# Attention maxima one and a half pairs ahead, and interleaved value blocks in the recurrent layer

## The chip, the cores and the metric

The kernel is one program on one core of one Trainium2 chip. The time is that of one execution on the device in microseconds; the numbers shown are the median of several runs and what one profiled execution left behind. TensorE (PE) multiplies, VectorE (DVE), ScalarE (ACT) and GpSimd (POOL) work on tiles in SBUF and PSUM, and SyncE (SP) issues most of the DMAs. Each engine takes its own instructions in the order in which they were written, and the engines wait for each other at semaphores alone.

## The reference

Token embeddings of 8 sequences of 1024 tokens, width 128, pass four layers, each with a residual. Cut to what matters here:

```
h = weight[tokens]                                          # 8 x 1024 x 128
h = h + rwkv(layernorm(h))        # time mix with a scan over 1024 steps, then
                                  #   kk = square(relu(fk @ Fk.T));  kv = kk @ Fv.T
                                  #   x + sigmoid(fr @ Fr.T) * kv
h = h + nibble_ffn(layernorm(h))  # arithmetic on marked tokens
h = h + fractal(layernorm(h))     # attention, 8 heads of 16, up to 5 levels deep:
    def fractal(x, depth):
        scores = einsum(q, k) * 128 ** -0.5
        attn = softmax(scores);   out = attn @ v
        entropy = mean(-sum(attn * log(attn)) / log(1024))
        if depth < 4: return out + (entropy < 0.8) * fractal(out, depth + 1)
h = h + experts(layernorm(h))     # 64 experts, 2 per token, capacity 256
```

All of it is float32. The softmax is exact in its maxima: each row's largest score is subtracted before the exponential, and the entropy that gates the next level comes from the same sums. With these inputs two levels of the attention run.

## The kernel before

The stages follow each other in one program: `stage_rwkv` (0 to about 526 us of the trace), `stage_attention` (two levels, 526 to 1686 and 1686 to 2830), `stage_route`, `stage_experts`, `stage_combine`. Only the first two are touched.

**Recurrent layer.** A software pipeline over the 8 sequences. In each step an engine does the front half of sequence f (embedding, norm, time mix, the scans), the back half of b = f - 1 (channel mix with its hidden and value blocks) and the end of e = f - 2 (nibble layer and the norm ahead of the attention). The order within a step is written out by hand for every engine, in the functions `step`. VectorE's pieces are `front_norm`, `front_args` (the scan `s_pp`), `back_mix` (which makes `s_fk`), `front_wkv` (the longest piece, up to `s_y`), `back_gate` (`s_rk`, which waits for the value blocks, `kv_done`), `emb_stats`, `front_out`, `back_nibble` and `end_attention`. TensorE does four hidden blocks (`hidden_block`, L493), each squared and rectified by ScalarE (`squared_relu`), the shifted product of the gate, and then four value blocks of four matmuls each. GpSimd makes the reciprocal deviations with power operations (`rstd_emb`, two of them for the embedding, since two norms follow each other) and one sum (`ACC`, L246) at the end of the step.

**Attention.** A level goes through 32 slots: a slot s is a pair of heads p = s mod 4 of a sequence b = s div 4. The steps of a slot are i = 0 to 15. In each step TensorE multiplies the scores of the next step (`scores_T`, L1352, into `s_scoreT`), a unit of plain scores for the maxima of a later pair (`unit`, L1314, into `s_score`), and the values (`products`, L1359). ScalarE makes the exponentials (L1241). VectorE reduces each unit to group maxima (`reduce_unit`, L995, into `s_mg`). In slot s the units are those of pair s + 2, and a prologue does those of pairs 0 and 1 whole.

Once a pair's 16 units are reduced, its maxima go this way: `join_groups` (VectorE, L1002 and L1004) joins them to `s_mx`, at i = 1 of the slot before the pair's own; GpSimd then takes `gaps` (L896, L899) and later `room_of`; `split_max` (VectorE, L1014 to L1021, four small operations in SBUF with a drain ahead of each) writes them as three bfloat16 parts, at i = 3; TensorE turns these (`turn_max`, L1321) into the bank `misc`, `copy_max` (L1026) takes them out at i = 8, and SyncE sends them by three DMAs to row 96 and on of `s_qa`, where the next slot's `first_scores` need them.

`misc` is one PSUM bank that all small products share. `uses_at` (L598) lists who has it at which step, and the counters `misc_full` and `misc_free` keep that order. `TM_AT` gives the steps of the projections `t0` to `t7`, which `add_bias` (L1030) takes out. The queries and keys are projected two pairs at a time in slots with p = 1 and p = 2 of the first seven sequences (`projected_at`), split by GpSimd into three parts (`split`, three operations of 128 x 1024, L861 to L865), stored to DRAM and loaded again by SyncE (`store_parts`, `load_parts`) in the layout of `s_qa` and `s_ka`. GpSimd's order in a slot is written out in its `slot` (L922).

## Time and profile before

| | us |
|---|---|
| median of 3 runs | 3380.48 (3376.95 to 3380.74) |
| the profiled execution | 3386.61 |
| its span in the trace | 3384.8 |
| PE busy | 2671.1 (79%) |
| DVE busy | 2341.4 (69%) |
| ACT busy | 1627.6 (48%) |
| POOL busy | 1260.7 (37%) |

The mean granted clock of TensorE is 0.886 of full. The profile is of one execution. A busy share is an average over stages that differ, so the page is read together with the windows of the stages. A wait in brackets behind a row of the timeline is the time in which the engine stood idle ahead of that row, and the name behind the arrow is who ended it; for queue entries that repeat (x4, x16) the row's duration is that of the whole group.

### The profile page before, as it was taken

The page shows a single profiled execution, that of the slowest core. Times are in us where ns is not written, and L with a number is a line of the kernel's source. Part 1 is how long each engine was busy: PE and PEld are TensorE (multiplying, and loading weights), DVE is VectorE, ACT ScalarE, POOL GpSimd, SP SyncE. Part 2 cuts the span into 40 slices and gives each one's busy share as a digit, 9 for nine tenths or more (in the row PEclk, how much of TensorE's full clock was granted, in tenths as well). Part 3 has the DMA queues.
Part 4 walks back from the last instruction along what each step waited for, and adds up shares of the span by engine and source line. Part 5 has one row for each costly group of instructions (what it writes and reads, how often), then busy time and mean ns, then how long its engine had stood idle before and what let it go on. Part 6 is the DMA issues. An engine that isn't in the chain of part 4 may idle for free. (4 is left out here: it accounts for less than half of the span.)

```text
span 3384.8 us, 57908 instructions
## 1 busy us (share of the span) xinstructions
PE 2671.1 (79%) x17373; PEld 1244.5 (37%) x17373; DVE 2341.4 (69%) x4505; ACT 1627.6 (48%) x2841; POOL 1260.7 (37%) x1940
## 2 busy tenths in 40 slices
PE   2767664999999999999779999999999995553461
PEld 1333321344444444444314444444444442332230
DVE  5888855777777777777367777777777762886224
ACT  2535341456565666565516565666656563331110
POOL 4344413324342433343124333333333321455562
PEclk8878785899999999999959999999999997776675
DMA  1500001011010110110010011010110100000436
GB/s 48 187 6 12 6 0 44 20 50 37 30 48 32 37 45 24 47 39 21 3 57 30 30 48 36 33 48 24 45 39 20 52 8 7 23 11 9 109 93 166
DMA packets 138047, 137.40 MB, mean 41 GB/s; under 512 B 39611, under 2 KB 104153, under 8 KB 137728
## 3 DMA queue, kind: packets, MB, share of 16 engines
q1 hardware_dynamic: 127488, 122.28, 11.2%
q0 software_dynamic: 10240, 11.25, 1.2%
q8 instruction: 154, 2.52, 0.3%
q14 instruction: 165, 1.35, 0.1%
HBM read 79.44 MB, written 63.05 MB: 42 GB/s over the span
## 5 line engine op out<-in xcount | busy, mean ns | idle before, releaser
L1241 ACT ACTIVATE s_pt<-s_scoreT 128x512 f32<-128x512 f32 x2048 | 1110.9, 596 | 760.2 <-PE s_scoreT L1352 607.6
L995 DVE TENSOR_REDUCE s_mg<-s_score 128x32 f32<-128x1024 f32 x1024 | 1242.7, 1222 | 263.7 <-PE s_score L1314 233.9
L1359 PE MATMUL s_psV<-s_pt,s_v_aug 128*64 128x512 f32 x4096 | 1070.9, 597 | 1.3 <-ACT s_oT L1225 0.9
L1314 PE MATMUL s_score<-s_ka,s_qa 96*64 96x512 bf16 x4096 | 652.6, 394 | 62.2 <-DMA s_qa<-parts_dram 38.8
L1352 PE MATMUL s_scoreT<-s_qa,s_ka 99*64 99x512 bf16 x4096 | 650.9, 384 | 49.4 <-ACT s_pt L1241 38.2
L1352 PEld LDWEIGHTS s_scoreT<-s_qa,s_ka 99*64 99x64 bf16 x4096 | 239.6, 109 | 601.5 <-ACT s_pt L1241 419.0
L896 POOL TENSOR_TENSOR s_mg<-s_mg,s_mx 128x512 f32<-128x512 f32 x64 | 67.0, 1047 | 1022.4 <-DVE s_mx L1002 1022.4
L1359 PEld LDWEIGHTS s_psV<-s_pt,s_v_aug 128*64 128x64 f32 x4096 | 301.7, 136 | 175.1 <-ACT s_oT L1225 22.3
L1314 PEld LDWEIGHTS s_score<-s_ka,s_qa 96*64 96x64 bf16 x4096 | 247.1, 111 | 278.1 <-DVE s_mg L995 74.5
L1614 POOL DMA_INDIRECT slot_x<-s_rows,s_slot_b x128 | 127.9, 999 | 118.7 <-DVE s_slot_b L1732 79.4
L1927 POOL DMA_INDIRECT pair_y<-s_ye,s_xe x128 | 125.1, 977 | 72.5 <-issue 37.3
L889 POOL TENSOR_TENSOR s_mg<-s_mg 128x256 f32<-128x256 f32 (+4 forms) x320 | 126.1, 394 | 69.7 <-issue 17.9
L861 POOL TENSOR_TENSOR s_parts<-s_qk,s_parts 128x1024 bf16<-128x1024 f32 x32 | 68.0, 2126 | 156.1 <-ACT s_parts L1221 156.1
L889 POOL TENSOR_TENSOR s_sq<-s_sq 128x256 f32<-128x256 f32 (+3 forms) x256 | 109.7, 429 | 38.1 <-issue 2.6
L1982 DVE TENSOR_TENSOR s_gT<-s_sg,s_psH 128x256 f32<-128x256 f32 x32 | 13.5, 421 | 155.3 <-ACT s_sg L1972 155.3
L1295 PE MATMUL s_misc<-s_w_tm,s_xT 128*64 128x384 f32 x512 | 113.0, 523 | 6.3 <-DVE s_qkv L1030 4.7
L994 DVE TENSOR_REDUCE s_all_low<-s_score 128x1 f32<-128x32 f32 x64 | 12.2, 191 | 150.0 <-PE s_score L1314 150.0
L1030 DVE TENSOR_TENSOR s_qkv<-s_misc,s_b_tm 128x384 f32<-128x384 f32 x128 | 71.1, 555 | 64.6 <-PE s_misc L1295 64.3
L1370 PEld LDWEIGHTS s_misc<-ident,s_oT 128*64 128x64 f32 x2048 | 86.0, 140 | 77.0 <-issue 77.0
L1941 PE MATMUL s_psX<-ident,s_xe 128*128 128x128 f32 x128 | 27.4, 353 | 100.4 <-DMA s_w<-in_w 100.4
L490 PE MATMUL s_psB<-s_fk,s_w_fk 128*128 128x512 f32 x128 | 75.7, 743 | 39.0 <-DVE s_fk L364 22.6
L485 PE MATMUL s_psF<-ident,s_den 128*128 128x128 f32 x64 | 15.7, 427 | 102.8 <-DVE s_den L297 102.8
(267 smaller groups left out, 3353.6 us busy)
## 6 DMA issues: line engine op xcount, KB each, us to landing
parts_dram<-s_parts SPq DMA_DIRECT2D x32, 768.0 KB, 3.3
s_ka<-parts_dram SPq DMA_DIRECT2D x128, 96.0 KB
s_qa<-parts_dram SPq DMA_DIRECT2D x128, 96.0 KB
slot_x<-s_empty SPq DMA_DIRECT2D x16, 516.0 KB, 7.0
s_xe<-slot_x SPq DMA_DIRECT2D x32, 258.0 KB, 2.8
pair_y<-s_empty SPq DMA_DIRECT2D x16, 512.0 KB, 7.0
s_ka<-parts_dram SPq DMA_DIRECT2D x128, 64.0 KB
s_qa<-parts_dram SPq DMA_DIRECT2D x128, 64.0 KB
```

Source lines behind the costliest of these rows:

```text
L490: last = pe.matmul(dst[:, bass.ts(h, HALF)], w, src[:, bass.ts(h, HALF)], start=start, stop=stop)
L889: pool.tensor_tensor(tile[:, :, 0:width], tile[:, :, 0:width], tile[:, :, width:2 * width], ALU.add)
L995: dve.tensor_reduce(mg[s % 2][:, i, :], score[:, i % 2, :, :].rearrange("p b n -> p (b n)").rearrange("p (g n) -> p g n", g=GROUPS), AX.X, ...
L1030: dve.tensor_tensor(qkv[:, j, :], misc[:, 0:3 * D], b_tm[:, :], ALU.add).then_inc(misc_free, 1)
L1241: act.activation(pt[:, h, i % 2, :], scoreT[:, h, :], ACT.Exp, scale=SCALE).then_inc(exp_done, 1)
L1295: last = pe.matmul(misc[c * TILE:(c + 1) * TILE, 0:3 * D], xT[:, bass.ts(2 * j + c, TILE)], w_tm[:, :], start=True, stop=True)
L1314: last = pe.matmul(score[c * TILE:(c + 1) * TILE, i % 2, half, :], qa[r][0:KROWS, h, bass.ts(2 * t + c, TILE)], ka[r][0:KROWS, h, bass.ts( ...
L1352: last = pe.matmul(scoreT[c * TILE:(c + 1) * TILE, h, :], ka[p][:, h, bass.ts(2 * t + c, TILE)], qa[p][:, h, bass.ts(th, HALF)], start=Tru ...
L1359: last = pe.matmul(psV[h * VW:(h + 1) * VW, :], v_aug[p][:, t, h, :], pt[:, h, i % 2, :], start=(t == 0), stop=(t == TPB - 1))
L1370: last = pe.matmul(misc[c * TILE:(c + 1) * TILE, j * 2 * OW:(j + 1) * 2 * OW], oT[:, th, bass.ts(2 * j + c, TILE)], used, start=True, stop ...
L1614: pool.indirect_dma_start(out=slot_x, out_offset=bass.IndirectOffsetOnAxis(ap=slot_b[:, k, j:j + 1], axis=0), in_=rows[k][:, j, :], in_off ...
L1927: pool.indirect_dma_start(out=pair_y, out_offset=bass.IndirectOffsetOnAxis(ap=xe[r][:, u, D:ROW].bitcast(I32), axis=0), in_=ye[r][:, u, :] ...
```

## The change

In the attention the units of the maxima run one and a half pairs ahead of the exponentials and no longer two: in slot s the first eight steps do units 8 to 15 of pair s + 1, the last eight do units 0 to 7 of pair s + 2 (`unit_at`). The prologue does 8 units of pair 1. `join_groups` moves to i = 7, `split_max` to i = 8, the use `m` of `misc` from i = 8 to i = 10, `o0` from 10 to 12, `t1` from 13 to 11 and `t2` from 14 to 13, `raise_gaps` from 4 to 12, `row_sums` of the first half from 12 to 14, `join_keys` from 14 to 15. GpSimd's order in a slot is written anew.

In the recurrent layer the value blocks stand between the hidden blocks and go to the bank `F1`, not `B0`; the nibble piece moves from the end of a step to the beginning of the next one, the norm for the attention behind it; the embedding's statistics stand ahead of `back_gate`; the sum `ACC` of GpSimd moves to the beginning of the step; and one power operation of 16 columns replaces two of 8, which needs one more small operation of VectorE for the second variance.

```
-                    pool.tensor_tensor(r[:, :], veps[LN_EMB][:, :], exponent[:, :], ALU.pow)
+                    pool.tensor_tensor(rs_emb[:, :, :].rearrange("p a t -> p (a t)"),
+                                       veps_emb[:, :, :].rearrange("p a t -> p (a t)"), exponent[:, :], ALU.pow)
...
+                    if e is not None:
+                        rstd(LN_NIB, e + 1)
...
+                    if b is not None:
+
+                        pool.drain()
+                        pool.tensor_tensor(emb_x2, emb_kept, x2, ALU.add).then_inc(sum_ready, 1)
...
                     if e is not None:
-                        end_attention(e)
+                        back_nibble(e)
                     if b is not None:
                         back_norm(b)
+                    if e is not None:
+                        end_attention(e)
...
                     if f is not None:
                         front_wkv(f)
+                        if emb_next:
+                            emb_stats(f + 1)
                     if b is not None:
                         back_gate(b)
...
-                        for j in range(HID // P):
-                            hidden_block(j, b)
+                        hidden_block(0, b)
+                        hidden_block(1, b)
+                        if f is not None:
+                            pe.wait_ge(gate_ready, f + 1)
+                        for j in range(2):
+                            hidden_block(j + 2, b)
+                            value_block(j, b)
                         pe.wait_ge(relu_out, 4 * b + 3)
                         shifted(B1, TO_FR, hB).then_inc(fr_done, 1)
+                        value_block(2, b)
                         pe.wait_ge(relu_out, 4 * b + 4)
...
+                        value_block(3, b).then_inc(kv_done, 1)
...
-TM_AT = {1: {9: 0, 13: 1, 14: 2, 15: 3}, 2: {9: 4, 13: 5}, 3: {4: 6, 6: 7}}
+TM_AT = {1: {9: 0, 11: 1, 13: 2, 15: 3}, 2: {9: 4, 13: 5}, 3: {4: 6, 6: 7}}
+AHEAD = STEPS // 2
+
+
+def unit_at(s, i):
+
+
+    pair, j = (s + 1, i + AHEAD) if i < AHEAD else (s + 2, i - AHEAD)
+    return (pair, j) if pair < SLOTS else None
...
-    if s < SLOTS - 1 and i == 8:
+    if s < SLOTS - 1 and i == 10:
         uses += ["m"]
...
-                    if with_max(s):
-                        gaps(s + 1, level)
...
+                    if s > 0:
+                        add_output((s - 1) % PAIRS, (s - 1) // PAIRS, use(level, s, "p1") + 1)
...
                     elif with_max(s):
                         squares(s + 1, level)
-                        room_of(s + 1, level)
...
+                    if with_max(s):
+                        gaps(s + 1, level)
...
                     if start is not None:
                         split(level * PROJECTIONS + (start // 2 + 1))
-                    if s > 0:
-                        add_output((s - 1) % PAIRS, (s - 1) // PAIRS, use(level, s, "p1") + 1)
+                    if with_max(s):
+                        room_of(s + 1, level)
...
-                        if i == 1 and with_max(s):
-                            join_groups(s + 1)
...
-                        if i == 3 and with_max(s):
+                        if i == AHEAD - 1 and with_max(s):
+                            join_groups(s + 1)
+                        if i == AHEAD and with_max(s):
                             split_max((p + 1) % PAIRS, s + 1)
...
-                        if with_unit(s):
-                            if i % TPB == 0:
-                                pe.wait_ge(qk_in[r][i // TPB], fill(level, s + 2) * (16 * N_QK))
-                            unit(r, i, (g + 2) * STEPS + i)
+                        if unit_at(s, i) is not None:
+                            pair, j = unit_at(s, i)
+                            if j % TPB == 0:
+                                pe.wait_ge(qk_in[pair % PAIRS][j // TPB], fill(level, pair) * (16 * N_QK))
+                            unit(pair % PAIRS, j, (level * SLOTS + pair) * STEPS + j)
```

What stands in a row on GpSimd in a slot with p = 1, around the split of the projections. Before (L906 and L908 end `room_of`, L861 to L865 are the split, L872 adds the output of the slot before):

```order
L906 TENSOR_SCALAR s_bound<-s_mg 128x16
L908 TENSOR_TENSOR s_all_room<-s_all_room,s_bound 128x16
L30 ISA
L861 TENSOR_TENSOR s_parts<-s_qk,s_parts 128x1024
L863 TENSOR_TENSOR s_qk<-s_qk,s_parts 128x1024
L865 TENSOR_TENSOR s_parts<-s_qk,s_parts 128x1024
L30 REGISTER_ALU
L872 TENSOR_TENSOR ACC<-ACC,X_tok 128x8x32
```

The same place after the change (L903 and L906 are `gaps`, L868 to L872 the split, L896 begins `room_of`):

```order
L924 COPY s_all_qn<-s_sq 128x8x2
L30 REGISTER_ALU
L926 COPY s_kn<-s_sq 128x16
L903 TENSOR_TENSOR s_mg<-s_mg,s_mx 128x512
L906 TENSOR_SCALAR s_all_room<-s_mx 128x16
L30 ISA
L868 TENSOR_TENSOR s_parts<-s_qk,s_parts 128x1024
L870 TENSOR_TENSOR s_qk<-s_qk,s_parts 128x1024
L872 TENSOR_TENSOR s_parts<-s_qk,s_parts 128x1024
L896 TENSOR_TENSOR s_mg<-s_mg 128x16x16
```

The split stood behind `room_of`; it now stands right behind `gaps`, which waits for VectorE's join.

On VectorE, in the same kind of slot, the join (L1002, L1004) and the split of the maxima (L1014 to L1021) before, at i = 1 and i = 3:

```order
L995 TENSOR_REDUCE s_mg<-s_score 128x32
L1002 TENSOR_REDUCE s_mx<-s_mg 128x16
L1004 TENSOR_TENSOR s_all_low<-s_all_low,s_mx 128x1
L990 REGISTER_ALU
L995 TENSOR_REDUCE s_mg<-s_score 128x32
L990 REGISTER_ALU
L995 TENSOR_REDUCE s_mg<-s_score 128x32
L1014 TENSOR_SCALAR s_mparts<-s_mx 128x16
L1016 SCALAR_TENSOR_TENSOR s_mrest<-s_mx,s_mparts 128x16
L1019 CAST s_mparts<-s_mrest 128x16
L1021 TENSOR_TENSOR s_mparts<-s_mrest,s_mparts 128x16
```

After the change they stand at i = 7 and i = 8 (L1010, L1012 and L1022 to L1029), with the reduce of one unit between them (L1003; L1002 is a small reduce ahead of a pair's first unit):

```order
L1010 TENSOR_REDUCE s_mx<-s_mg 128x16
L1012 TENSOR_TENSOR s_all_low<-s_all_low,s_mx 128x1
L998 ISA
L1002 TENSOR_REDUCE s_all_low<-s_score 128x1
L1003 TENSOR_REDUCE s_mg<-s_score 128x32
L1022 TENSOR_SCALAR s_mparts<-s_mx 128x16
L1024 SCALAR_TENSOR_TENSOR s_mrest<-s_mx,s_mparts 128x16
L1027 CAST s_mparts<-s_mrest 128x16
L1029 TENSOR_TENSOR s_mparts<-s_mrest,s_mparts 128x16
L998 REGISTER_ALU
L1003 TENSOR_REDUCE s_mg<-s_score 128x32
```

There is one reduce between the join and the split of the maxima instead of two.

On TensorE, in a step of the recurrent layer, the hidden blocks (`s1_w_fk`), the shifted product (`s1_w_now`, `s1_w_prev`) and the value blocks (`s1_w_fv`) before:

```order
L490 MATMUL s1_psB0<-s1_fk,s1_w_fk 128x512 x2
L496 ISA
L490 MATMUL s1_psB1<-s1_fk,s1_w_fk 128x512 x2
L496 REGISTER_ALU
L490 MATMUL s1_psB0<-s1_fk,s1_w_fk 128x512 x2
L521 REGISTER_ALU
L490 MATMUL s1_psB1<-s1_hB,s1_w_now 128x512 x2
L490 MATMUL s1_psB1<-s1_hB,s1_w_prev 128x512 x2
L523 REGISTER_ALU
L490 MATMUL s1_psB0<-ACC,s1_w_fv 128x512 x8
```

and after:

```order
L485 MATMUL s1_psB1<-s1_fk,s1_w_fk 128x512 x2
L485 MATMUL s1_psF1<-ACC,s1_w_fv 128x512 x2
L491 REGISTER_ALU
L485 MATMUL s1_psB0<-s1_fk,s1_w_fk 128x512 x2
L485 MATMUL s1_psF1<-ACC,s1_w_fv 128x512 x2
L524 REGISTER_ALU
L485 MATMUL s1_psB1<-s1_hB,s1_w_now 128x512 x2
L485 MATMUL s1_psB1<-s1_hB,s1_w_prev 128x512 x2
L485 MATMUL s1_psF1<-ACC,s1_w_fv 128x512 x2
L527 REGISTER_ALU
L485 MATMUL s1_psF1<-ACC,s1_w_fv 128x512 x2
```

Only the last value block now stands behind the wait for the last ReLU (L527); before, all four did.

## Rows read from the trace of the kernel before

**Rows 1.** The windows of two stretches; after each engine its busy us and instructions.

```profile
core 0: us, PE busy (x) PEld busy (x) DVE busy (x) ACT busy (x) POOL busy (x), PEclk, DMA share, GB/s
...
100.00:400.00 300.00, 207.71 (x553) 98.48 (x552) 261.09 (x583) 142.07 (x186) 130.43 (x120) 0.84 0.13 42
...
700.00:1560.00 860.00, 822.94 (x6148) 373.24 (x6144) 655.31 (x1055) 517.47 (x965) 314.81 (x589) 1.00 0.11 37
```

**Rows 2.** Waits of VectorE, 0 to 527 us: total us, times, longest.

```profile
DVE s_rk L371 <- PE s_psB L490: 50.4, 8, 21.8
DVE s_pp L315 <- ACT s_ks L448: 23.9, 8, 10.8
DVE s_den L297 <- POOL s_nb L215: 7.3, 2, 6.0
...
DVE H_tok L386 <- POOL s_rs L242: 6.1, 8, 2.3
...
DVE s_rk L362 <- ACT s_hB L454: 4.5, 1, 4.5
```

**Rows 3.** Timeline of VectorE, recurrent layer: start us, us, name, idle before.

```profile
199.86 2.29 DVE L315 TENSOR_TENSOR_SCAN s_pp<-s_decay,s_ks 128x1024 f32<-128x1024 f32 x1 [1.90 <-ACT s_ks L448]
...
231.86 1.22 DVE L371 TENSOR_TENSOR s_rk<-s_gateB,s_psB 128x1024 f32<-128x1024 f32 x1 [4.25 <-PE s_psB L490]
...
235.59 1.22 DVE L352 TENSOR_TENSOR ACC<-s_x,s_psF 128x1024 f32<-128x1024 f32 x1
```

**Rows 4.** Timeline of TensorE in the same step.

```profile
224.72 7.03 PE L490 MATMUL s_psB<-ACC,s_w_fv 128*128 128x512 f32 x16
```

**Rows 5.** Timeline of GpSimd, steps 0 and 1 of the recurrent layer.

```profile
24.49 1.67 POOL L212 TENSOR_TENSOR s_rs_ln<-s_rs_ln,s_exponent 128x8 f32<-128x8 f32 x1 [0.15 <-issue]
...
75.76 2.35 POOL L246 TENSOR_TENSOR ACC<-ACC 128x1024 f32<-128x1024 f32 x1 [0.18 <-issue]
```

**Rows 6.** Timeline of VectorE beside the GpSimd sum.

```profile
74.02 4.17 DVE L297 TENSOR_SCALAR s_den<-s_emb,s_mv,s_rs_ln 128x128 f32<-128x128 f32 x8 [1.27 <-POOL s_nb L215]
```

**Rows 7.** Timeline of VectorE, prologue of the attention.

```profile
599.28 19.05 DVE L995 TENSOR_REDUCE s_mg<-s_score 128x32 f32<-128x1024 f32 x16
```

**Rows 8.** The page's costliest groups: the units of TensorE.

```profile
L1314 PE MATMUL s_score<-s_ka,s_qa 96*64 96x512 bf16 x4096 | 652.6, 394 | 62.2 <-DMA s_qa<-parts_dram 38.8
```

**Rows 9.** Windows of TensorE behind three of the fourteen stalls.

```profile
690.40:699.40 9.00, 8.96 (x58) 0.68 0.24 81
960.40:969.40 9.00, 8.96 (x74) 1.00 0.23 79
1094.70:1103.70 9.00, 8.97 (x64) 0.81 0.24 80
```

**Rows 10.** Timeline of TensorE, slot with p = 1, steps 9 and 10.

```profile
944.64 0.60 PE L1314 MATMUL s_score<-s_ka,s_qa 96*64 96x512 bf16 x4
945.07 1.02 PE L1359 MATMUL s_psV<-s_pt,s_v_aug 128*64 128x512 f32 x4
945.93 0.63 PE L1370 MATMUL s_misc<-ident,s_oT 128*64 128x66 f32 x16
```

**Rows 11.** Timeline of VectorE in the same slot.

```profile
938.82 1.22 DVE L995 TENSOR_REDUCE s_mg<-s_score 128x32 f32<-128x1024 f32 x1 [1.36 <-PE s_score L1314]
...
941.70 0.27 DVE L1026 CAST s_mT<-s_misc 48x128 bf16<-48x128 f32 x1
```

**Rows 12.** Timeline of GpSimd in the same slot.

```profile
941.14 2.13 POOL L861 TENSOR_TENSOR s_parts<-s_qk,s_parts 128x1024 bf16<-128x1024 f32 x1 [4.60 <-ACT s_parts L1221]
```

**Rows 13.** Timeline of VectorE, prologue: the first split of the maxima.

```profile
595.77 0.89 DVE L1014 TENSOR_SCALAR s_mparts<-s_mx 128x16 bf16<-128x16 f32 x1
```

**Rows 14.** Timeline of GpSimd at the same time.

```profile
595.59 1.05 POOL L896 TENSOR_TENSOR s_mg<-s_mg,s_mx 128x512 f32<-128x512 f32 x1 [12.75 <-DVE s_mx L1002]
```

**Rows 15.** One line's instructions, L1014: durations ns min/median/max.

```profile
L1014 DVE TENSOR_SCALAR s_mparts<-s_mx x64: 174/175/894, 595.8 to 2771.2; 128x16 bf16<-128x16 f32 x64
```

**Rows 16.** One line's instructions, L386.

```profile
L386 DVE TENSOR_SCALAR H_tok<-H_tok,s_rs,s_nb x64: 330/335/2360, 133.3 to 517.5; - x40, 128x128 f32<-128x128 f32 x24
```

More of the change, by code:

```diff
@@ L350, in front_out @@
                     dve.wait_ge(x1_ready, f + 1)
+                    if not (isinstance(f, int) and f == 0):
+                        dve.wait_ge(sum_ready, f)
                     dve.wait_ge(wo_done, f + 1)
@@ L405, in step @@
                     if f is not None:
-                        if emb_next:
-                            emb_stats(f + 1)
                         front_out(f)
-                    if b is not None:
-                        back_nibble(b)
                 emb_stats(0)
@@ L448, in step @@
                         act.activation(ks[:, :], F1[:, :], ACT.Copy).then_inc(kv_copied, 1)
-                    if e is not None:
-                        act.wait_ge(rstd_ready[LN_ATT], e + 1)
-                        normalize(LN_ATT, lambda j: X_tok[:, e * TPB + j, :], lambda j: H_tok[:, e * TPB + j, :])
                     if b is not None:
@@ L455, in step @@
                                        scale=vec(LN2G)).then_inc(hB_ready, 1)
+                    if e is not None:
+                        act.wait_ge(rstd_ready[LN_ATT], e + 1)
+                        normalize(LN_ATT, lambda j: X_tok[:, e * TPB + j, :], lambda j: H_tok[:, e * TPB + j, :])
                     if f is not None:
@@ L497, in hidden_block, with value_block @@
                     wide((B1, B0)[j % 2], w_fk[:, bass.ts(j, P)], fk).then_inc(relu_in, 1)
+                def value_block(j, b):
+                    return wide(F1, w_fv[:, j, :], hidden[:, j, :], start=(j == 0), stop=(j == HID // P - 1))
                 def shifted(dst, k, h):
@@ L610, in uses_at @@
         uses += [f"t{TM_AT[p][i]}"]
-    if s < SLOTS - 1 and i == 8:
+    if s < SLOTS - 1 and i == 10:
         uses += ["m"]
-    if i == 10:
+    if i == 12:
         uses += ["o0"]
@@ L932, in slot @@
                         values(3)
+                    if s > 0:
+                        add_output((s - 1) % PAIRS, (s - 1) // PAIRS, use(level, s, "p1") + 1)
+                    if p == 0 and not last:
+                        pool.drain()
+                        stage(level, b + 1)
                     if p == 3 and not last:
-                        room_of(s + 1, level)
                         wait_apart(pool, misc_free, use(level, s, "t7") + 1 + BEGIN, preset)
@@ L937, in slot @@
                         values(1)
-                        squares(s + 1, level)
                     elif with_max(s):
                         squares(s + 1, level)
-                        room_of(s + 1, level)
-                    if p == 0 and not last:
-                        pool.drain()
-                        stage(level, b + 1)
+                    if with_max(s):
+                        gaps(s + 1, level)
+                    if p == 3 and not last:
+                        squares(s + 1, level)
                     if start is not None:
                         split(level * PROJECTIONS + (start // 2 + 1))
-                    if s > 0:
-                        add_output((s - 1) % PAIRS, (s - 1) // PAIRS, use(level, s, "p1") + 1)
+                    if with_max(s):
+                        room_of(s + 1, level)
                     if s == SLOTS - 1:
@@ L1162, in body @@
                     copy_max(first_use(level, "m0") + 1)
-                    for i in range(STEPS):
+                    for i in range(AHEAD):
                         reduce_unit(1, i, level)
@@ L1245, in slot @@
                             copy_out(0, g * STEPS + TPB)
-                        if i == 4 and with_max(s):
+                        if i == 12 and with_max(s):
                             raise_gaps(s + 1, level)
@@ L1441, in body @@
                     turn_max(first_use(level, "m0"), level * SLOTS + 1)
-                    for i in range(STEPS):
-                        if i % TPB == 0:
-                            pe.wait_ge(qk_in[1][i // TPB], (level * BATCH + 1) * (16 * N_QK))
+                    pe.wait_ge(qk_in[1][0], (level * BATCH + 1) * (16 * N_QK))
+                    for i in range(AHEAD):
                         unit(1, i, base + STEPS + i)
```

64 lines of the change are left out of this document (22 added, 42 removed).

## The prediction, made before the changed kernel ran

> **What bounds the kernel now.** I read the windows first [rows 1]. In the recurrent layer (100 to 400 us) VectorE is busy 261 of 300 us, TensorE 208: VectorE sets the pace, so what counts there is VectorE's idle time. In the attention (700 to 1560 us) TensorE is busy 823 of 860 us at full clock, VectorE 655: TensorE sets the pace, and what counts is what TensorE does not do in a row. The changed functions lie in these two stages alone, so the rest of the span (about 550 us behind 2830) stays. The sum below is made against the profiled execution, 3386.6 us (span 3384.8); the median of the three runs is 3380.5, 6.1 us less, and the last step takes that off.
>
> **Recurrent layer.** The table of waits of VectorE [rows 2] gives four waits to look at.
>
> The wait of `s_rk` for the value blocks is 50.4 us in 8 steps, the longest 21.8 in the last, where there is no forward half beside it; the other seven make 28.6. In the step at 231.86 it is 4.25 [rows 3]. Count from the end of `back_mix` (209.1, where the nine operations between it and `s_rk`, 18.5 us with the 6.55 us reciprocal among them, begin). TensorE ends the values at 231.75, 22.6 later: its work is 4 hidden blocks, two shifted products and 16 value matmuls of 7.03 us [rows 4], about 17.9 at full clock, and the rest is waiting for ReLUs and some half clock. With value blocks 0 and 1 between the hidden blocks and 2 behind the shifted product, TensorE has work while ScalarE squares, and only one block of 1.76 (7.03/4) stands behind the last ReLU: about 19.9 after `back_mix`, and this is a bound from above if the clock is full. VectorE comes to `back_gate` at 227.6 (231.86 less its idle 4.25), 18.5 after `back_mix`, plus the embedding's statistics that now stand ahead of it (2.6 us: in the old place they fill the time from the end of `s_rk`, 233.0, to `ACC` at 235.59 [rows 3]): 21.1. So it comes 1.2 us late and finds the values done. In the last forward step no embedding follows, 18.5 against 19.9, and 1.1 to 1.4 stays. I take 27.5 off; if TensorE's half clock eats the 1.2 us of cover, 1 to 2 us per step stay.
>
> The wait of the scan `s_pp` for `s_ks` is 23.9 us: 17.9 in steps 0 and 1 (the longest 10.8), which have no finished sequence to normalize and keep it, and 6.0 in the other six (1.90 at 199.86) [rows 2, 3]. ScalarE has `s_ks` 9.7 us after `front_norm`'s end; VectorE fills that with `end_attention` and `back_norm` now, and with `back_nibble` (4.0 us) too after the change, 12.8 us: the 6.0 go.
>
> The embedding's two power operations of 1.67 us [rows 5] become one of 16 columns. The price of one with 16 is not shown: 1.67 if a fixed part rules, 3.34 if the elements do; I take the middle, 2.5. Of the 5.84 us that the seven operations span (from the first power to the end of `s_nb`, 26.66), 2.5 and about 1.0 for `s_nb` stay: 2.35 off in step 0, where all wait for them, and in step 1 the wait of 1.27 goes, in the row of 7.3 for both [rows 2, 6]. In step 1 the sum `ACC` of 2.35 us on GpSimd [rows 5] ran beside `front_norm`, which took 4.17 us instead of 2.1 [rows 6]; it now runs beside `back_norm`, ahead of a 7.17 us wait: 1.8 off. The added statistic costs 0.1 x 8 = 0.8.
>
> The tail: the last back step had no forward half, and waited 4.5 us for `s_hB` and up to 2.3 for the rstd of the nibble step [rows 2]. Now `back_nibble` of the sequence before stands there and covers both in part: 6.5 off; the last wait of 21.8 becomes 20.7, 1.1 off. Sum: -27.5 -6.0 -2.35 -1.27 -1.8 -6.5 -1.1 +0.8 = **-45.7** (bounds -28, with the half clock and the 3.34, and -50).
>
> **Attention, what goes.** (a) The prologue did 16 reduces of pair 1, 19.05 us [rows 7], before the first exponential. Eight stay: -9.5. The other eight units now lie in slot 30, where TensorE had none; a unit takes TensorE 0.43 us (944.64 to 945.07) [rows 10]: +3.5. Net -6.0 per level, **-12** for two.
> (b) TensorE waits 38.8 us for `s_qa` from DRAM [rows 8]: 11.1 in the two prologues stay (the unit is still first there). The other 27.7 are 14 stalls of 1.5 to 3.5 us, at the first unit of every fourth slot. That unit is now wanted at i = 8, some 14 us later: **-27.7**, all hidden.
> (c) The clock: 690.40 shows 0.68 in 9 us after a stall of 3.51, 1094.70 shows 0.81 after 3.24, 960.40 shows 1.00 after 2.28 [rows 9]; of the 14, six were followed by a fall, both of those above 3 us among them. 0.81 of 9 us costs 1.7 us, 0.68 costs 2.9: 5 x 1.7 + 2.9 = **-11.4**.
>
> **Attention, what comes.** `join_groups` and `split_max` move from i = 1 and 3 to i = 7 and 8, the turn of the maxima from 8 to 10. GpSimd waits for the join (`gaps`), and in slots p = 1 and 2 it now goes from `gaps` straight to `split`, three operations of 2.13 us, with `room_of` behind them; the squares come ahead. Before, `split` began at 941.14 [rows 12], beside VectorE's reduces, casts and adds out of PSUM, and these took what they always take (the reduce 1.22, `s_mT` 0.27) [rows 11]. What it never met were operations that read only SBUF. Such ones do wait: `s_mparts` L1014, median 0.175 us, took 0.89 at 595.77 and ended with the `s_mg` operation of GpSimd (595.59 + 1.05) [rows 13, 14, 15]; the tensor_scalar L386, median 0.335, took 2.36 beside the 2.35 us sum [rows 5, 16].
>
> The four operations of `split_max` read only SBUF. Let T be the end of the join: reduce of unit 7 (ends 940.04 in the slot shown [rows 11]) and the join of 0.85, so T = 940.9. GpSimd: gaps T + 0.14 to 1.19, room to 1.47, first operation of `split` from there. VectorE: reduce 8 to T + 1.53, L1014 (L1022 in the changed kernel) from T + 1.62, blocked until T + 3.6. Each stands behind a drain; the next comes through in the 0.14 us gap between two operations of GpSimd, the third is blocked by the second, the fourth comes through: the maxima are split at T + 6.2 and not T + 2.6. Behind them on VectorE wait reduce 9 (T + 7.6) and the bias of `t0` or `t4` (T + 8.15), which frees the `misc` bank for TensorE's turn of the maxima. TensorE is at that turn at T + 4.5 (945.93 of [rows 10], less the turn that stood at i = 8). It waits **3.8 us**. There are 7 such slots with p = 1 and 7 with p = 2 in each level, 28: **+106**. Bounds: one blocked operation gives 1.95 (55 in all), none 0, three 5.9 (165). I take two, from the drains' gaps as the trace has them. With p = 3 and p = 0 GpSimd has short or no work there, and the maxima are ready in time.
>
> The Trainium skill, "SBUF — State Buffer", section "Who interferes with whom", says that the port pair of VectorE and GpSimd is locked for a whole instruction, that a tensor_reduce or an operation with at most one SBUF input outside the two-port modes stays free of it, and that two SBUF inputs or a two-port copy or tensor_scalar do not. By that rule the trace agrees, both for the reduce and for L1014.
>
> After 3.8 us of idleness the granted clock may fall as it did after the two stalls above 3 us. Bounds 0 and 28 x 1.7 = 48; I take three in four, **+35.7**.
>
> Other edits of this stage cost nothing: the copy of the maxima and its three DMAs need about 4 us from i = 10, and `first_scores` wants them at i = 15, at least 7.4 us later; the store of the parts starts 1.4 us later with 10 to spare; `room_of` is due at the next slot's i = 8; `raise_gaps` at i = 12 and `join_keys` at i = 15 wait for things long done. If that cover were gone for the maxima, it would cost up to the 5.8 us per slot that it costs in the last slot, which has no units.
>
> **Sum.** 3386.6 - 45.7 - 12 - 27.7 - 11.4 + 106.4 + 35.7 = 3431.9; less 6.1: **3425 us**, 1.3% slower.
>
> **Rivals.** (1) The operations slip by. VectorE would have to reach L1022 before GpSimd starts the first `split` operation, a lead of 0.15 us that my own timing denies but by less than it is sure of. With no block the change is worth -96.8: 3284. For it: short operations of VectorE do get through gaps. Against it: then L1024 meets the 2.13 us operation. (2) One block alone: -96.8 + 55 + about 18 of clock = 3357. (3) Two blocks, but the clock holds: 3425 - 36 = 3390, the point where gains and stall nearly cancel. (4) Three blocks and the clock falls each time: 3386.6 - 96.8 + 165 + 48 - 6.1 = 3497. (5) The recurrent layer does not give what it promises: TensorE's interleaved chain ends late by half clock, and VectorE still waits 3 us in each of seven steps, +20: 3445. (6) The load of pair 4k+4 is still late at i = 8: excluded, 14 us against 3.5.
>
> **How the numbers follow.** Two blocks with the clock falling 0.38 (its own range 3395 to 3450), the same with a slack recurrent layer 0.08, three blocks 0.12, two blocks with the clock held 0.13, one block 0.17, none 0.12. Leaving out the no-block case and the upper end of the three-block case gives 3345 to 3475. A measurement of this kernel tells 0.2% (6.8 us) from no change. Slower: 0.38 + 0.08 + 0.12 and half of case 3, 0.65; within 0.2%: the other half, 0.07; faster: 0.28.
>
> **What would show it.** Right, if L1022 or L1027 of the changed kernel take up to 2.1 us in 28 slots, TensorE's row for the turn of the maxima is preceded by idle time of about 3.8 us, and the granted clock in 700 to 1560 is under 1.00. If these rows show 0.2 us, the case is rival 1. The DRAM waits outside the prologues must be gone, VectorE's wait for the values near 22 us in all, and the attention start about 45 us earlier. Wrong also, if TensorE waits at `first_scores` for the maxima.

## The result: 3420.8 us, and the profile after

| | before | changed |
|---|---|---|
| median, us | 3380.6 (3377.0 to 3382.9, 4 runs) | 3420.8 (3419.7 to 3425.3, 4 runs) |
| profiled execution | 3386.6 | 3419.7 |

The ratio is 1.0122, with a 95% interval of 1.0105 to 1.0140: slower by 1.2%. The forecast was 3425, in a range of 3345 to 3475.

The two parts went opposite ways. These are stretches of the two traces, marked by the first unit's reduce and by the starts of the exponentials (us). They add up to +33, as the two profiled executions do; the medians lie 40.2 apart, because the profiled execution of the kernel before was 6 us above its median:

| stretch | before | changed | difference |
|---|---|---|---|
| start to the first reduce of the maxima (recurrent layer, projections) | 573.4 | 540.5 | -32.9 |
| from there to level 0's first exponential (prologue) | 44.1 | 34.9 | -9.2 |
| level 0, first to last exponential | 1050.9 | 1090.3 | +39.4 |
| between the levels, with the second prologue | 98.2 | 88.3 | -9.9 |
| level 1, first to last exponential | 1044.3 | 1093.0 | +48.7 |
| rest | 573.9 | 571.1 | -2.8 |

The page of the changed kernel, the busy line and the granted clock of TensorE:

```profile
PE 2690.2 (79%) x17373; PEld 1214.0 (36%) x17373; DVE 2442.5 (71%) x4513; ACT 1628.5 (48%) x2841; POOL 1255.5 (37%) x1900
...
PEclk8988866999999999999779999999999997776675
```

TensorE's waits in the first 2850 us (line and who ended it: us in total, times, longest). The line on `s_qa` is the one that was 38.8 us [rows 8]; the first line did not exist:

```profile
PE s_misc L1329 <- DVE s_qkv L1038: 82.4, 28, 3.0
...
PE s_score L1322 <- DMA s_qa<-parts_dram: 11.3, 2, 5.7
```

The turn of the maxima (L1329) waits 82.4 us, 28 times, never more than 3.0. What stands before it on VectorE, in the first slot with p = 1 (timeline: start, us, line, idle before):

```profile
625.23 0.69 DVE L1010 TENSOR_REDUCE s_mx<-s_mg 128x16 f32<-128x512 f32 x1
626.01 0.16 DVE L1012 TENSOR_TENSOR s_all_low<-s_all_low,s_mx 128x1 f32<-128x1 f32 x1
...
626.32 1.22 DVE L1003 TENSOR_REDUCE s_mg<-s_score 128x32 f32<-128x1024 f32 x1
627.63 1.99 DVE L1022 TENSOR_SCALAR s_mparts<-s_mx 128x16 bf16<-128x16 f32 x1
629.70 0.18 DVE L1024 SCALAR_TENSOR_TENSOR s_mrest<-s_mx,s_mparts 128x16 f32<-128x16 f32 x1
629.94 1.95 DVE L1027 CAST s_mparts<-s_mrest 128x16 bf16<-128x16 f32 x1
631.97 0.18 DVE L1029 TENSOR_TENSOR s_mparts<-s_mrest,s_mparts 128x16 bf16<-128x16 f32 x1
632.32 1.23 DVE L1003 TENSOR_REDUCE s_mg<-s_score 128x32 f32<-128x1024 f32 x1 [0.17 <-issue]
633.46 0.55 DVE L1038 TENSOR_TENSOR s_qkv<-s_misc,s_b_tm 128x384 f32<-128x384 f32 x1
```

GpSimd at the same time:

```profile
626.07 1.05 POOL L903 TENSOR_TENSOR s_mg<-s_mg,s_mx 128x512 f32<-128x512 f32 x1 [10.73 <-DVE s_mx L1010]
627.20 0.20 POOL L906 TENSOR_SCALAR s_all_room<-s_mx 128x16 f32<-128x16 f32 x1
627.46 2.13 POOL L868 TENSOR_TENSOR s_parts<-s_qk,s_parts 128x1024 bf16<-128x1024 f32 x1
629.73 2.13 POOL L870 TENSOR_TENSOR s_qk<-s_qk,s_parts 128x1024 f32<-128x1024 f32 x1
632.00 2.13 POOL L872 TENSOR_TENSOR s_parts<-s_qk,s_parts 128x1024 bf16<-128x1024 f32 x1
```

and TensorE:

```profile
630.44 1.02 PE L1367 MATMUL s_psV<-s_pt,s_v_aug 128*64 128x512 f32 x4
634.15 0.27 PE L1329 MATMUL s_misc<-ident_bf,s_mparts 128*48 128x128 bf16 x1 [2.68 <-DVE s_qkv L1038]
```

The join's reduce L1010 ends at 625.92; "T +" below counts from there. L1022, which takes 0.175 us alone, starts 0.17 us after GpSimd's L868 and ends with it at 629.6 (1.99 us). L1024 comes through the gap of 0.14 us, L1027 is held until L870 ends (1.95 us), L1029 comes through again, and the maxima are split at T + 6.2. The reduce and the bias L1038 of `t0` follow, and TensorE, done with its products at 631.5, stands until 634.15. The reduces beside GpSimd's operations take 1.22 as ever [rows 11]. The same two lines over the whole trace (durations in ns, min/median/max):

```profile
L1022 DVE TENSOR_SCALAR s_mparts<-s_mx x64: 174/728/2007, 563.2 to 2814.6; 128x16 bf16<-128x16 f32 x64
```

```profile
L1027 DVE CAST s_mparts<-s_mrest x64: 174/176/1956, 564.4 to 2815.9; 128x16 bf16<-128x16 f32 x64
```

The granted clock in 9 us behind three of the 28 waits (the stretch and its us, TensorE's busy us and instructions, the granted clock, DMA share, GB/s). At 1.00 TensorE has the full 2.4 GHz; under it, a part of the stretch ran at the lower level of 1.2 GHz:

```profile
634.20:643.20 9.00, 9.00 (x67) 0.82 0.25 94
673.00:682.00 9.00, 8.98 (x77) 1.00 0.23 92
812.10:821.10 9.00, 8.95 (x55) 0.66 0.23 92
```

In 18 of the 28 it falls under 0.9, to 0.65 in the deepest. From 700 to 1560 us it is 0.98 in all, where it was 1.00 before.

In the recurrent layer, VectorE's waits up to 487 us, which answer to [rows 2]:

```profile
DVE s_rk L371 <- PE s_psF L485: 22.4, 2, 20.5
DVE s_pp L313 <- ACT s_ks L448: 16.3, 2, 11.1
DVE s_bb L328 <- ACT s_e2b L459: 9.6, 6, 1.6
...
DVE H_tok L386 <- POOL s_rs L219: 4.5, 8, 2.3
DVE s_den L295 <- POOL s_nb L208: 4.2, 1, 4.2
```

The wait for the values is down from 50.4 to 22.4 us, and only the last two steps have it. The line on `s_bb` is new: this scan of VectorE waits for ScalarE's exponential `s_e2b`.

### The profile page after: what moved, and what is told of

It reads as the page before. It is cut to its first block and busy times, and to the rows that moved or that the text cites. A ratio compares the mean times of both kernels' runs of the same rounds, so it can differ in the third digit from the quotient of the medians.

```text
span 3418.0 us, 57808 instructions
## 1 busy us (share of the span) xinstructions
PE 2690.2 (79%) x17373; PEld 1214.0 (36%) x17373; DVE 2442.5 (71%) x4513; ACT 1628.5 (48%) x2841; POOL 1255.5 (37%) x1900
## 5 line engine op out<-in xcount | busy, mean ns | idle before, releaser
L1003 DVE TENSOR_REDUCE s_mg<-s_score 128x32 f32<-128x1024 f32 x1024 | 1243.3, 1222 | 364.5 <-PE s_score L1322 334.8
L1322 PE MATMUL s_score<-s_ka,s_qa 96*64 96x512 bf16 x4096 | 645.3, 393 | 25.8 <-DVE s_mg L1003 13.7
L1360 PEld LDWEIGHTS s_scoreT<-s_qa,s_ka 99*64 99x64 bf16 x4096 | 230.2, 110 | 610.0 <-ACT s_pt L1249 482.0
L1367 PEld LDWEIGHTS s_psV<-s_pt,s_v_aug 128*64 128x64 f32 x4096 | 292.3, 138 | 191.8 <-ACT s_oT L1233 21.9
L1322 PEld LDWEIGHTS s_score<-s_ka,s_qa 96*64 96x64 bf16 x4096 | 238.2, 112 | 241.1 <-DVE s_mg L1003 50.6
L879 POOL TENSOR_TENSOR ACC<-ACC,X_tok 128x256 f32<-128x256 f32 x64 | 46.4, 725 | 491.2 <-DVE X_tok L1052 491.2
L903 POOL TENSOR_TENSOR s_mg<-s_mg,s_mx 128x512 f32<-128x512 f32 x64 | 67.0, 1047 | 430.3 <-DVE s_mx L1010 430.3
L896 POOL TENSOR_TENSOR s_mg<-s_mg 128x256 f32<-128x256 f32 (+4 forms) x320 | 125.6, 392 | 209.5 <-ACT s_mg L1239 172.5
L887 POOL COPY s_v_aug<-s_qkv 128x256 f32<-128x256 f32 x64 | 25.5, 398 | 283.6 <-DVE s_qkv L1038 161.6
L1038 DVE TENSOR_TENSOR s_qkv<-s_misc,s_b_tm 128x384 f32<-128x384 f32 x128 | 71.0, 555 | 76.0 <-PE s_misc L1303 75.7
L896 POOL TENSOR_TENSOR s_sq<-s_sq 128x256 f32<-128x256 f32 (+3 forms) x256 | 109.5, 428 | 36.6 <-issue 0.5
L212 POOL TENSOR_TENSOR s_rs<-s_veps,s_exponent 128x8 f32<-128x8 f32 x24 | 52.2, 2174 | 131.0 <-DVE s_veps L290 131.0
```

What stands on the lines that cost most here:

```text
L896: pool.tensor_tensor(tile[:, :, 0:width], tile[:, :, 0:width], tile[:, :, width:2 * width], ALU.add)
L1003: dve.tensor_reduce(mg[s % 2][:, i, :], score[:, i % 2, :, :].rearrange("p b n -> p (b n)").rearrange("p (g n) -> p g n", g=GROUPS), AX.X, ...
L1038: dve.tensor_tensor(qkv[:, j, :], misc[:, 0:3 * D], b_tm[:, :], ALU.add).then_inc(misc_free, 1)
L1322: last = pe.matmul(score[c * TILE:(c + 1) * TILE, i % 2, half, :], qa[r][0:KROWS, h, bass.ts(2 * t + c, TILE)], ka[r][0:KROWS, h, bass.ts( ...
L1360: last = pe.matmul(scoreT[c * TILE:(c + 1) * TILE, h, :], ka[p][:, h, bass.ts(2 * t + c, TILE)], qa[p][:, h, bass.ts(th, HALF)], start=Tru ...
L1367: last = pe.matmul(psV[h * VW:(h + 1) * VW, :], v_aug[p][:, t, h, :], pt[:, h, i % 2, :], start=(t == 0), stop=(t == TPB - 1))
```

## The experiments

**One wait: the split behind the maxima.** GpSimd waits for `m_ready` before it splits the projections.

```
                     if start is not None:
+                        wait_apart(pool, m_ready, level * SLOTS + s + 2, preset)
                         split(level * PROJECTIONS + (start // 2 + 1))
```

> The changed kernel with one wait added: GpSimd begins the split of the projections only when VectorE has split the maxima (m_ready). My theory, that the two engines' operations in SBUF block each other there: L1022 and L1027 fall from 2.0 us to under 0.2, TensorE's 28 waits of 2.94 us (82.4 us) before the turn of the maxima go, and with them most of the 45 us that the fallen clock cost in the attention: about 3300 us (3290 to 3315), faster than both kernels. Rival, that the late place of the maxima itself is the trouble (turn at i = 10, one step after the bias of t0): the waits stay in part, and the time stays above 3360. Second rival, that the later split makes the store and the loads of the next pairs late: a new wait for s_qa, up to 14 times 1.2 us, 3317.

Measured: 3294.3 us, ratio to before 0.9753 (0.9737 to 0.9769). The line of waits of L1329 on L1038 is gone from TensorE's table; the first instruction of the split of the maxima, here L1023, has its old 0.175 us in all 28 slots. What is longer in this row (0.57 in 14 other slots, 0.90 in the prologues and at the levels' ends) is much the same in the changed kernel:

```profile
L1023 DVE TENSOR_SCALAR s_mparts<-s_mx x64: 174/175/896, 563.0 to 2687.9; 128x16 bf16<-128x16 f32 x64
```

and the other one that had been held, here L1028:

```profile
L1028 DVE CAST s_mparts<-s_mrest x64: 174/175/177, 564.3 to 2689.1; 128x16 bf16<-128x16 f32 x64
```

The two levels take 1028.8 and 1028.7 us in place of 1090.3 and 1093.0: 125.8 us for one line of code. Of these 82.4 are the waits. Most of the other 43.4 is the clock: with windows of 40 us laid over both levels, and each window's length times what its granted clock lacks to 1.00 summed up, the changed kernel loses 42.8 us and this one 2.4. The late place of the maxima was not the trouble, and no wait for `s_qa` came back outside the prologues. This kernel is 2.5% faster than the one before.

**One block in place of two.** The same wait behind the first of the split's three operations.

```
                     pool.tensor_tensor(parts[:, 1, :], qk32[:, :], parts[:, 0, :], ALU.subtract)
                     pool.drain()
+                    if maxima is not None:
+                        wait_apart(pool, m_ready, maxima, preset)
```

> The same wait, but behind the first of the three operations of the split, so that one operation of split_max is blocked and not two. My theory (every blocked operation costs its 2 us once on VectorE, and TensorE pays what sticks out over its arrival 5.3 us behind the join): L1022 stays at 2.0 us, L1027 falls to 0.2, the maxima are ready 4.3 us behind the join and the bias of t0 comes 6.3 us behind it, so TensorE waits about 1.1 us in 28 slots, 31 us, with few falls of the clock: 3300 + 31 + 5 to 10 = about 3338. If instead the wait on GpSimd's side moves the block to another operation of VectorE, the time is near that of the changed kernel, 3420. If one block has slack enough, it equals the kernel with the wait before the whole split, 3300.

Measured: 3332.2 us (3326.6 to 3336.8), ratio 0.9860 (0.9843 to 0.9878). The wait, and the two lines (here L1024 and L1029):

```profile
PE s_misc L1331 <- DVE s_qkv L1040: 33.4, 28, 1.6
```

```profile
L1024 DVE TENSOR_SCALAR s_mparts<-s_mx x64: 174/725/2005, 563.3 to 2728.6; 128x16 bf16<-128x16 f32 x64
```

```profile
L1029 DVE CAST s_mparts<-s_mrest x64: 174/175/176, 564.6 to 2729.9; 128x16 bf16<-128x16 f32 x64
```

28 waits of 1.19 us, 33.4 in all. The levels take 1048.7 and 1048.6, 39.8 us more than with the wait in its right place, 6.4 more than the waits. The same sum over the windows gives 3.2 us for the clock, against 2.4 without a block, and in the 9 us behind each of the 28 waits the granted clock is 1.00: it does not fall here. Where the 6.4 went stays open; the profiled execution is also the slowest of its four runs, 4.5 above the median. Three points now: no block, no wait; one, 1.19 us and a full clock; two, 2.94 us and 40.4 us of clock in 28 waits, 1.4 for each.

**Each part alone.** The kernel before with the changed recurrent layer:

> The kernel before with the changed recurrent layer alone. The changed kernel's first unit is reduced at 540.5 us instead of 573.4. Theory: the two parts of the change are independent, 3380.6 - 33 = 3348 us. Rival: the attention of before gives part back since TensorE's clock or the first loads start from another state, within 5 us of it.

Measured: 3337.7 us (3333.9 to 3343.9), ratio 0.9888 (0.9872 to 0.9905), 40 us less than the 3377.7 beside it, where I expected 33. Its first reduce is at 537.9, 35.5 earlier than before. In this trace the `s_qa` waits are 31.4 us and not 38.8, with the same code for them, so figures from two traces differ by some us for reasons outside the change; that this is where the rest of the 40 came from is not shown. The kernel before with the changed attention:

> The kernel before with the changed attention alone. Theory: independent parts, 3420.8 + 33 = 3454 us, or 3380.6 - 19 (prologues) + 88 (slots) + some 3 of slack = 3450; all of the loss is in this part. Rival: part of the loss came with the recurrent layer: below 3440.

Measured: 3457.6 us (3456.2 to 3459.8), ratio 1.0239 (1.0222 to 1.0256), 79.9 us more. Its waits of the turn are 82.3 us, 28 times. -40.0 and +79.9 make +39.9; the whole change made +40.2. Within these few us the parts are independent, and all of the loss is in the attention.

**The split behind `room_of`,** its old place, with no wait added:

```
-                    if start is not None:
-                        split(level * PROJECTIONS + (start // 2 + 1))
                     if with_max(s):
                         room_of(s + 1, level)
+                    if start is not None:
+                        split(level * PROJECTIONS + (start // 2 + 1))
```

> The changed kernel with the split of the projections behind room_of, as before the change, and no added wait. Theory: room_of waits for ScalarE's raise_gaps at i = 12, so the split runs at i = 13 and on, far behind split_max, and the block goes without any wait written for it: L1022 and L1027 at 0.18 us, no wait of TensorE before the turn of the maxima, 3294 (3288 to 3304). Its loads come some 10 us later, which the 14 us of slack of the first unit at i = 8 should take; if they do not, TensorE waits for s_qa again, up to 28 us, 3320. Rival: the three operations now hold up row_sums and the outputs at the next slot's start, and TensorE waits for them instead: above 3310.

Measured: 3297.6 us (3295.6 to 3300.1), ratio 0.9751 (0.9732 to 0.9770): the same as with the wait. L1022:

```profile
L1022 DVE TENSOR_SCALAR s_mparts<-s_mx x64: 174/175/895, 563.8 to 2689.2; 128x16 bf16<-128x16 f32 x64
```

and TensorE's wait for `s_qa` is that of the two prologues, though the split here begins at 638.9, 11 us later than in the changed kernel:

```profile
PE s_score L1322 <- DMA s_qa<-parts_dram: 12.1, 2, 6.1
```

So the order of GpSimd in two of four slots was the whole loss. What the split meets at i = 13 and on costs nothing that can be seen.

The next four runs take the kernel whose split waits (3294.3 us, first reduce at 540.8) as their base, and ask about the recurrent layer.

**The values in a row again.**

```
-                        for j in range(2):
-                            hidden_block(j + 2, b)
-                            value_block(j, b)
+                        for j in range(2):
+                            hidden_block(j + 2, b)
...
+                        pe.wait_ge(relu_out, 4 * b + 4)
+                        for j in range(3):
+                            value_block(j, b)
```

> The kernel whose split waits (3294 us), with the four value blocks of the recurrent layer again in a row behind the last ReLU, in the bank F1; all else as changed. Theory: VectorE now comes to s_rk 22.8 us behind back_mix (18.5 before, plus 2.7 for the embedding's statistics and 1.6 of wait for s_e2b), and four value blocks in a row would be done 22.6 behind it, so the interleaving is worth almost nothing in the six full steps, and 1 to 2.5 us in each of the last two: 3294 + 0 to 4. Rival, the sense of my prediction: the interleaving is what took the wait of 4.2 us per step away: 3310 to 3320.

Measured: 3296.6 us (3296.0 to 3301.5), ratio 0.9751 (0.9734 to 0.9767), against 0.9753 of its base. The first reduce is at 545.9, 5.1 later. The wait for the values stays away, and a small one behind it appears, for the product with Wo that TensorE does after them:

```profile
DVE s_rk L371 <- PE s_psF L485: 23.6, 2, 21.0
...
DVE ACC L352 <- PE s_psF L532: 4.8, 7, 1.3
```

With the statistics in their new place and the wait for `s_e2b` ahead of it, the interleaving is worth 5 us up to the first reduce, and 2.3 between the medians; the whole drop of this wait was 28.

**The embedding's statistics behind `back_gate` again.**

```
                         front_wkv(f)
-                        if emb_next:
-                            emb_stats(f + 1)
                     if b is not None:
                         back_gate(b)
                     if f is not None:
+                        if emb_next:
+                            emb_stats(f + 1)
                         front_out(f)
```

> The kernel whose split waits (3294 us), with the embedding's statistics again behind back_gate; the value blocks stay interleaved. Theory: VectorE comes to s_rk 20.1 us behind back_mix, the values are done 21.9 behind it (TensorE runs its first two hidden blocks at half clock, 6.8 us), so 1.7 us of wait come back in six steps: 3294 + 10 = 3304. Rival, that the interleaving alone covers the values: 3294 to 3296.

Measured: 3303.6 us (3300.2 to 3305.8), ratio 0.9766 (0.9750 to 0.9783); the first reduce is at 550.2, 9.4 later.

```profile
DVE s_rk L371 <- PE s_psF L485: 31.8, 8, 20.2
```

31.8 us in 8 steps in place of 23.7 in 2. The new ones are 0.87 us in the first step and 1.79 in each of the next five, 9.8 in all; the seventh fell from 3.54 to 1.85. The same six steps had 25.5 us in the kernel before. The moved statistics, then, hide 9.8 of them, and the interleaving and the new wait of 1.6 us for `s_e2b` together the other 15.7; with the statistics moved, the run before this one says, the interleaving has little left to do.

**The attention's norm first.** VectorE does `end_attention` ahead of `back_norm`, and ScalarE the normalization ahead of `s_hB`.

```
                         back_nibble(e)
-                    if b is not None:
-                        back_norm(b)
                     if e is not None:
                         end_attention(e)
+                    if b is not None:
+                        back_norm(b)
```

> The kernel whose split waits (3294 us), and in the recurrent layer the attention's norm ahead of the back norm, on VectorE and on ScalarE; the nibble piece stays first. It asks where the new wait of 1.6 us in six steps (s_bb for s_e2b, 9.6 us) came from. Theory: GpSimd's power operation for that norm (L212) now starts 0.17 us behind VectorE's scan L313, which reads two tiles of SBUF, and is held up until the scan ends (3.58 us instead of 1.64, and 0.97 instead of 0.20 for s_nb), so ScalarE normalizes late and the exponentials are late; GpSimd's copy L233 in its wake makes L323 1.37 us instead of 0.69. With the norm earlier all of this goes: 9.6 + 4 off, some 4 given back since VectorE now reaches the values 0.7 us too early in six steps: 3285 (3280 to 3290). Rival: the 3.2 us of normalization on ScalarE ahead of the exponentials cost the wait wherever GpSimd is: s_bb still waits, 3292 to 3296.

Measured: 3307.6 us (3304.4 to 3312.8), ratio 0.9780 (0.9763 to 0.9797): 13 us slower, outside both forecasts. (This view ends at 487 us; the last wait for the values, 20.2 us, comes later here.)

```profile
DVE H_tok L386 <- POOL s_rs L219: 16.2, 7, 2.3
...
DVE s_rk L362 <- ACT s_hB L454: 4.6, 1, 4.6
```

The wait of `s_bb` is gone, as the theory had it, but `back_norm` had been the cover of another: L386 now comes straight behind the nibble's statistics and waits 2.3 us for GpSimd's power in seven steps (16.2 us, 4.9 in the base). Over the whole stretch to the first reduce, at 553.3 and so 12.5 later than in the base, these two rows cost 13.6 and 4.6 more, and the values, the product behind them and the other waits some 2; the row of `s_bb` gives back 9.6. L323 is 4.0 shorter, but L318, which writes `s_e2b`, is 5.0 longer: it now starts while GpSimd's copy L233 runs. The run moved two things, and decides nothing on the first alone; hence the next.

**VectorE waits for the norm.**

```
                         end_attention(e)
+                        dve.wait_ge(rstd_ready[LN_ATT], e + 1)
```

> The kernel whose split waits (3294 us), and VectorE waits for GpSimd's reciprocal deviation of the attention's norm (rstd_ready) before the scan L313 of the recurrent layer. Theory: the scan holds GpSimd's power operation (L212, 3.58 us beside it, 1.64 alone), and that alone makes the exponentials late: with the wait, L212 is 1.64 to 1.75 in all its places, VectorE waits 2.1 us in six steps before the scan, and the 1.6 us wait of s_bb for s_e2b is gone; L323 goes back to 0.69 unless GpSimd's copy L233 now meets another operation. The time hardly moves (2.1 - 1.6 - 0.7 per step, -1 to +5 us), since one wait takes the other's place; what tells is the rows. Rival (ScalarE's 3.2 us of normalization ahead of the exponentials is the cause, wherever GpSimd is): s_bb still waits 1.6, and the time is 3294 + 13.

Measured: 3297.0 us (3296.7 to 3299.1), ratio 0.9749 (0.9727 to 0.9771), against 0.9753 of its base: no change. In the changed kernel GpSimd's power operation beside the scan, and VectorE in the same step:

```profile
187.85 3.58 POOL L212 TENSOR_TENSOR s_rs<-s_veps,s_exponent 128x8 f32<-128x8 f32 x1 [4.46 <-DVE s_veps L290]
191.57 0.97 POOL L227 TENSOR_TENSOR s_nb<-s_nmean,s_rs 128x8 f32<-128x8 f32 x1
192.69 1.89 POOL L233 COPY ACC<-s_emb 128x1024 f32<-128x1024 f32 x1
```

```profile
187.68 2.29 DVE L313 TENSOR_TENSOR_SCAN s_pp<-s_decay,s_ks 128x1024 f32<-128x1024 f32 x1
...
193.75 1.37 DVE L323 TENSOR_SCALAR s_ratio<-s_ratio 128x1024 f32<-128x1024 f32 x1
...
199.21 2.29 DVE L328 TENSOR_TENSOR_SCAN s_bb<-s_e1b,s_e2b 128x1024 f32<-128x1024 f32 x1 [1.60 <-ACT s_e2b L459]
```

and in the experiment:

```profile
186.47 1.67 POOL L212 TENSOR_TENSOR s_rs<-s_veps,s_exponent 128x8 f32<-128x8 f32 x1 [4.46 <-DVE s_veps L290]
188.27 0.20 POOL L227 TENSOR_TENSOR s_nb<-s_nmean,s_rs 128x8 f32<-128x8 f32 x1
```

```profile
188.61 2.29 DVE L313 TENSOR_TENSOR_SCAN s_pp<-s_decay,s_ks 128x1024 f32<-128x1024 f32 x1 [2.23 <-POOL s_nb L227]
...
195.22 0.74 DVE L323 TENSOR_SCALAR s_ratio<-s_ratio 128x1024 f32<-128x1024 f32 x1
...
198.37 2.28 DVE L328 TENSOR_TENSOR_SCAN s_bb<-s_e1b,s_e2b 128x1024 f32<-128x1024 f32 x1
```

```profile
194.07 1.04 ACT L460 ACTIVATE s_e2b<-s_e2b 128x1024 f32<-128x1024 f32 x1
```

The power takes 1.67 us where no scan stands beside it, L323 0.74 and not 1.37, and `s_bb` waits for nothing. ScalarE's 3.2 us of normalization are still ahead of its exponentials, so they alone do not make the wait: GpSimd, held by the scan, does. The added wait also starts VectorE's scan 2.2 us later, which by itself would hide a wait of 1.6; but `s_e2b` is done at 195.11, 3.3 us before `s_bb` asks for it, so 1.1 us of room would be left without those 2.2. (In the changed kernel GpSimd was held by 1.9 us in L212 and 0.8 in L227, 2.7 together and more than the 1.6.) The 2.2 us wait before the scan takes the place of the others, and the sum stays.

## Why the prediction held, and where it missed

It held in its sign, in its size (3425 against 3420.8) and in its main mechanism. Part of the closeness is luck. Two terms missed by 13 and 16 us in opposite directions. And the sum was made against the profiled execution: there it says 3431.9, and the changed kernel's took 3419.7, 12 us less. The 6.1 us taken off at the end (which give 3425.8, not 3425) are the distance of one execution of the kernel before from its median; the changed kernel's lies 1.1 us below its own.

- **The blocked operations** of VectorE: held, to the number. Two of four were held (I took two, bounds none and three), the maxima were split at T + 6.23 in every one of the 28 slots (forecast 6.2), the turn was at T + 8.23 (forecast 8.3), the same within 0.02 us in all. The rivals of none and of one block fell; the experiments built both, and they gave 3294 (forecast 3284) and 3332 (forecast 3357).
- **TensorE's wait**: forecast 3.8 us and 106 in all, measured 2.94 and 82.4. The step that failed is where TensorE stands without the block: I took T + 4.5, from the timeline before less the turn that stood at i = 8, and it is done with its products only at T + 5.3 (5.6 in the first such slot of a level, hence 2.68 there and 2.96 elsewhere).
- **The clock**: forecast 35.7 for 28 falls at three in four, 1.7 each; measured 40.4 by the windows, from 18 falls, some of them deeper (0.65 in 9 us, 3.1 us): fewer than I took, and dearer. Wait and clock together: forecast 142.1, measured 125.8 by the levels with and without the block.
- **The waits for `s_qa`**: forecast to go but for 11.1 us; 11.3 stay. With the prologues (forecast -12 with the units of slot 30) and the clock (-11.4) the attention without its blocks was to give 51 us; it gave 58, by the levels and prologues of the kernel whose split waits.
- **The recurrent layer**: forecast -45.7, measured -32.9 (in the run of that part alone -35.5 by the first reduce and -40.0 by the medians). The waits that I said would stay did: 22.4 for the values ("near 22") and 16.3 for `s_ks` (17.9). What failed is that moving `end_attention` to the front of the scan was costed at nothing. The same kind of block that I followed on the attention's side holds GpSimd here: 1.6 us of new wait for `s_e2b` in six steps, 9.6, and L323 at 1.37 for 0.69 in six steps, 4.0. Together they are 13.6 of the missing 12.8; the smaller terms missed by up to 2.5 us each, both ways. It is the shortfall that rival 5 allowed for, but not by its path: VectorE waits for no values in the six full steps. The 16-column power measured 2.94 us, in the bounds of 1.67 to 3.34 and above the 2.5 that I took.
- **The 27.5 us of the values**: the number came, by another balance. I reckoned VectorE at `s_rk` 21.1 us behind `back_mix` and the values done at 19.9, "a bound from above". In the full steps of the changed kernel VectorE is there at 22.8 and the values are done at 21.9: both are late with ScalarE, whose ReLUs and gate stand behind the late exponentials. In the last run, where VectorE waits for the norm and these are not late, VectorE comes at 21.07 and the values are done at 19.7 to 20.2, as reckoned. What I had not asked is what each edit is worth alone. Against an arrival of 22.8 the four values in a row, done at 22.65 in the run that has them so, are in time as well, so in the changed kernel the interleaving is worth only about 5 us; against 21.1 it would be worth 22.6 less 21.1, 1.5 us a step, an estimate that no run here tests.

## What to carry to other kernels

Before a small VectorE operation on SBUF is moved, look at what GpSimd does at the place where it lands, and before a GpSimd operation is moved, at what scans and two-input operations of VectorE stand there; a chain of four operations of 0.2 us took 4.5 us in place of 0.9 for this alone. Where nothing but the pace of a third engine keeps two such operations apart (here GpSimd's `split` had stood behind a wait for ScalarE), write the order down: one wait on GpSimd, which had time, gave 126 us, and the old order of GpSimd 123. And where a change has several parts that each hide the same wait, undo them one at a time, since each looks like the cause when read alone.

## What the runs showed of the hardware

VectorE and GpSimd hold each other up with no semaphore between them, so the engines do not wait for each other at semaphores alone, and it goes both ways. VectorE's L1022 and L1027 started 0.17 and 0.21 us behind an operation of GpSimd and ended with it; L323, which started while GpSimd's copy L233 ran, took 1.37 us in place of 0.69. GpSimd's power operation L212, which took 1.64 to 1.75 us in all its 24 places in the kernel before, took 3.58 beside a scan of VectorE's that began 0.17 us ahead of it. In the rows of L1022, L1027 and the scan the one that started first ran at its own speed. The Trainium skill, "SBUF — State Buffer", section "Who interferes with whom", has this as its rule (issue order and not the operation's shape decides), and names operations with two SBUF inputs among those that contend; by that rule the scan's row agrees.

A power operation of 16 columns costs 2.94 us, one of 8 costs 1.64: 1.3 us for 8 more columns. If the rest goes by columns too, 0.3 us of it is fixed, an estimate from these two.

The fall of the granted clock is not in proportion to the idleness ahead of it: with nearly the same work around them, none of the 28 waits of 1.19 us (the mean) in the run with one block was followed by a fall, and 18 of the 28 of 2.94 in the changed kernel were, 1.4 us for each wait. Nor does the length of the wait alone decide. In the run of the recurrent layer alone TensorE still waits for `s_qa` in the attention, 1.25 us at 1183.3 and 1.20 at 1051.0, and the 9 us behind these show both:

```profile
1183.30:1192.30 9.00, 8.97 (x64) 0.81 0.24 81
1051.00:1060.00 9.00, 8.96 (x74) 1.00 0.24 84
```

What makes the difference is not shown.
